# Attention warm-up in its own order: batch 0 prepared alone, batches 1 to 3 prepared between the first projections

**Trace summary.** One profiled execution on the slowest core, in us unless ns is written; L12 is line 12 of the kernel. 1 busy time (PEld: TensorE's weight loads), 2 busy tenths in 40 slices (PEclk: granted clock), 3 DMA queues, 4 the chain that ended last, 5 costly groups with the idle time before them and its releaser, 6 DMA issues. The chain is left out here.

```text
span 752.8 us, 13005 instructions
## 1 busy us (share of the span) xinstructions
PE 601.3 (80%) x3608; PEld 526.6 (70%) x3609; DVE 590.2 (78%) x1477; ACT 427.4 (57%) x1016; POOL 413.3 (55%) x474
## 2 busy tenths in 40 slices
PE   1369999999999999999998438872858329999980
PEld 0258999999999999999997337651646227788870
DVE  5848888988889888898889401999989846777866
ACT  2338888888888988888888302022111105555640
POOL 5536668767687567866666213847787407000073
PEclk9999999999999999999999959966967658999995
DMA  8057676668666785666663078352434215333376
GB/s 303 22 135 168 174 169 162 160 160 201 172 155 153 170 207 147 162 171 155 162 160 100 32 261 266 87 168 84 158 128 144 93 39 171 99 98 103 100 216 196
DMA packets 73484, 113.15 MB, mean 150 GB/s; under 512 B 8017, under 2 KB 47953, under 8 KB 72145
## 3 DMA queue, kind: packets, MB, share of 16 engines
q1 hardware_dynamic: 68480, 96.72, 48.1%
q0 software_dynamic: 2832, 13.63, 5.2%
q10 hardware_dynamic: 2112, 2.10, 0.8%
HBM read 39.28 MB, written 22.81 MB: 82 GB/s over the span
## 5 line engine op out<-in xcount | busy, mean ns | idle before, releaser
L323 POOL TENSOR_TENSOR sc<-sc,rc 128x128 f32<-128x128 f32 (+3 forms) x256 | 176.3, 720 | 113.7 <-DVE rc L623 113.7
L500 ACT ACTIVATE sc<-sc,nm 128x128 f32<-128x128 f32 (+3 forms) x256 | 140.6, 553 | 3.5 <-DVE nm L615 3.5
L603 DVE CUSTOM_DVE_ANT_0 sc<-sps,madd 128x512 f32<-128x512 f32 (+3 forms) x256 | 119.7, 487 | 28.8 <-PE sps L406 26.7
L629 DVE TENSOR_TENSOR pl<-tps,ph 128x512 fp32r<-128x512 f32 (+1 forms) x192 | 111.2, 593 | 11.9 <-ACT ph L511 11.8
L406 PE MATMUL sps<-kk,qq 128*128 128x128 f32 (+3 forms) x512 | 105.2, 327 | 0.0
L511 ACT ACTIVATE ph<-tps 128x512 fp32r<-128x512 f32 (+1 forms) x192 | 96.4, 520 | 11.7 <-PE tps L419 10.9
L419 PE MATMUL tps<-ident,sc 128*128 128x128 f32 x640 | 93.0, 275 | 5.7 <-DVE pl L629 3.1
L406 PEld LDWEIGHTS sps<-kk,qq 128*128 128x128 f32 x512 | 81.1, 190 | 8.7 <-DVE mx L603 0.4
L419 PEld LDWEIGHTS tps<-ident,sc 128*128 128x128 f32 x640 | 73.5, 140 | 13.8 <-POOL sc L323 4.6
L432 PE MATMUL zps<-ph,vv 128*128 128x512 f32 (+3 forms) x256 | 79.1, 320 | 1.3 <-DVE pl L629 1.3
L1133 ACT ACTIVATE wa<-ww 128x2048 f32<-128x2048 f32 x9 | 17.2, 1907 | 101.3 <-DMA ww<-in_w 69.7
(11 more groups left out here) (173 smaller groups left out, 1519.7 us busy)
## 6 DMA issues: line engine op xcount, KB each, us to landing
kk<-kqt SPq DMA_DIRECT2D x128, 256.0 KB, 4.4
qq<-kqt SPq DMA_DIRECT2D x128, 128.0 KB, 2.4
ww<-in_w POOLq DMA_DIRECT2D x9, 1024.0 KB, 6.1
zt<-zz SPq DMA_DIRECT2D x32, 256.0 KB, 2.8
zs<-zt SPq DMA_DIRECT2D x16, 512.0 KB, 4.0
hb<-rows_in SPq DMA_DIRECT2D x39, 128.0 KB, 2.0
rows_out<-yb SPq DMA_DIRECT2D x39, 128.0 KB, 1.7
rows_in<-zero SPq DMA_DIRECT2D x1, 2944.0 KB, 11.8
```

Of the source, the lines that this page charges most:

```text
L323: pool.tensor_tensor(e, e, rc[:, n % NSB, i:i + 1].to_broadcast([P, S_W[i]]), ALU.mult).then_inc(s_nrm, 1)
L500: last = act.activation(e, e, ACT.Exp, bias=nm[:, n % NSB, i:i + 1], scale=SCALE, accum_out=rs[:, n % NSB, i:i + 1])
L603: last = dve.tensor_tensor_reduce(out=sc[:, n % NSB, S_OFF[i]:S_OFF[i] + S_W[i]], in0=sps[:, where, col:col + S_W[i]], in1=madd[:, b, S_OF ...
L629: dve.tensor_tensor(pl[:, n % 2, o:o + w], tps[:, (n + m) % 2, 0:w], ph[:, n % 2, o:o + w].bitcast(F32), ALU.subtract).then_inc(s_pl[m], 1)
```

**Timings so far.**

- median of 3 runs: 758.22 us (756.61 to 759.15)
- profiled execution, its own time: 754.41 us
- its span in the profile: 752.8 us
- mean granted TensorE clock: 0.917
- PE busy over the span: 601.3 us (80%)
- DVE busy: 590.2 us (78%)
- ACT busy: 427.4 us (57%)
- POOL busy: 413.3 us (55%)

**Task.**

```python
x = x + L0_xattn(layernorm(x), ctx, ctx, mask, W_Q, W_K, W_V, W_O, b_Q, b_K, b_V, b_O)   # 16 heads of 64, causal
x = x + L0_ffn(layernorm(x), ...)                                                        # shared + 8 experts, top 1

# attention, B = 4, S = 512, D = 256
q = einsum('bpm,hmd->bphd', query_input, W_Q) + b_Q      # k and v alike, from ctx
attn_scores = einsum('bqhd,bkhd->bhqk', q, k) / 8
attn_scores = where(causal, attn_scores, -1e5) + additive_attention_mask
pattern = softmax(attn_scores)
z = einsum('bkhd,bhqk->bqhd', v, pattern)
```

**Patch.**

- The loads are issued in another order: `x` and context of batch 0, then the identity, the first key and query weights, the bias, `x` of batch 1, the value weights, context of batch 1, the mask of batch 0, `x` of batches 2 and 3, the mask of the other batches.
- Batch 0 alone is prepared before the first projections. Batches 1, 2 and 3 are normalised, transposed and split between the projections of units 0, 1 and 2. The projections wait for their own batch.
- The transposes of `x` use the PSUM tile `tps` instead of `pps`.
- The mask table is made for batch 0 in step -2 and for the rest in step -1. The maxima of the mask go into steps 1 to 3 of the first turn.
- `xin` and `cin` share the space of `ph`, `pl` and `zz` in place of that of other tiles, and the mask has space of its own.
- The steady steps are as before.

```diff
 @block.sync
-            sp.dma_start(ident[:], ident_d).then_inc(s_const, 16)
-            sp.dma_start(bias[:], bkq_d).then_inc(s_const, 16)
-            for b in range(B):
-                if b < 2:
-                    ... xin[:, b] ... cin[:, b]
-                if b == 0:
-                    ... wkq_raw ... wv_raw
...
+            rows_in(0)
+            sp.dma_start(cin[:, 0], ctx_t[:, :, 0:S]).then_inc(s_cin[0], 16)
+            sp.dma_start(ident[:], ident_d).then_inc(s_const, 16)
+            sp.dma_start(wkq_raw[:], wkq[0]).then_inc(s_wkq, 16)
+            sp.dma_start(bias[:], bkq_d).then_inc(s_const, 16)
+            rows_in(1)
+            sp.dma_start(wv_raw[:], wv[0]).then_inc(s_wv, 16)
+            sp.dma_start(cin[:, 1], ctx_t[:, :, S:2 * S]).then_inc(s_cin[1], 16)
+            sp.dma_start(maskb[:, 0], mask[0]).then_inc(s_mask, 16)
+            rows_in(2)
+            rows_in(3)
+            sp.dma_start(maskb[:, 1:], mask[1:].rearrange("b p n -> p b n")).then_inc(s_later, 16)
             for b in range(2, B):
                 sp.wait_ge(s_clo, b - 1)
                 sp.dma_start(cin[:, b % 2], ctx_t[:, :, b * S:(b + 1) * S]).then_inc(s_cin[b % 2], 16)
 @block.gpsimd
+            def first_steps(p, go):
+                if p == -3:
+                    power(0)
+                    context_low(0)
+                    split_kq(0, 0, 0)
+                    power(1)
+                    split_kq(0, 0, 1)
+                    split_v(0, 0)
+                    context_low(1)
+                    power(2)
+                if p == -1:
+                    go(probs, 1, EVEN)
+                go(values_high, 2)
+                go(values_low, 2)
+                if p == -2:
+                    context_low(2)
+                    power(3)
+                    diagonals(0, 1)
+                    context_low(3)
+                if p == -1:
+                    diagonals(1, B)
 @block.tensor
-            pe.wait_ge(s_xl, B)
-            pe.wait_ge(s_clo, B)
...
+                if turn == 0 and u < NU and c == 0:
+                    if which == K_:
+                        pe.wait_ge(s_clo, b + 1)
+                    if which == Q_:
+                        pe.wait_ge(s_xl, b + 1)
...
+            def first_steps(p, go):
+                if p == -3:
+                    normal_rows(0)
+                go(keys, 3)
+                go(queries, 3)
+                go(values, 3)
+                if p < -1:
+                    normal_rows(p + 4)
+                go(scores, 1, ODD, 3)
+                ...
+                if p == -2:
+                    normal_rows(3)
+                go(transposes, 1, EVEN, 0)
+                go(transposes, 1, EVEN, 1)
 @block.scalar
+                if p == -3:
+                    context_high(0)
+                    x_high(0)
+                go(values_copy, 2)
+                go(keys_high, 3)
+                go(queries_high, 3)
+                if p < -1:
+                    context_high(p + 4)
+                    x_high(p + 4)
+                if p == -2:
+                    act.wait_ge(s_mask, 16)
+                    mask_tiles(0, 1)
+                    context_high(3)
+                    x_high(3)
+                if p == -1:
+                    act.wait_ge(s_later, 16)
+                    mask_tiles(1, B)
 @block.vector
+                if p == -3:
+                    moments(0)
+                    normalise(0)
+                    moments(1)
+                    x_low(0)
+                    normalise(1)
+                go(keys_low, 3)
+                go(queries_low, 3)
+                if p < -1:
+                    moments(p + 5)
+                    x_low(p + 4)
+                    normalise(p + 5)
+                ...
+                if p == -2:
+                    x_low(3)
...
+                if turn == 0:
+                    mask_limits(p)          # the reduce at p = 1, three small maxima at 2, future at 3
```

More of the change, by code:

```diff
@@ L80, in attention_seen_keys @@
         ch, cl = sb("ch", [P, KT, T], F32R), sb("cl", [P, KT, T], F32R)
-        with nc.sbuf_tensor("xin", [P, B, QT, D], F32) as xin:
-            pass
         vv = sb("vv", [P, 2, QT * 4, 2 * DH], F32R)
-        with nc.sbuf_tensor("cin", [P, 2, KT, S], F32) as cin:
-            pass
         kqt = sb("kqt", [P, 2, 2, S], F32R)
         ident = sb("ident", [P, P])
-        with nc.sbuf_tensor("maskb", [P, B, S], F32) as maskb:
-            pass
-        vt = sb("vt", [P, B, S])
+        maskb = sb("maskb", [P, B, S])
+        vt = sb("vt", [P, 1, S])
         tilemax = sb("tilemax", [P, B, QT])
@@ L110, in attention_seen_keys @@
         rc = sb("rc", [P, NSB, QT])
+        with nc.sbuf_tensor("xin", [P, B, QT, D], F32) as xin, nc.sbuf_tensor("cin", [P, 2, KT, S], F32) as cin:
+            pass
         ph, pl = sb("ph", [P, 2, S_ALL], F32R), sb("pl", [P, 2, S_ALL], F32R)
@@ L122, in attention_seen_keys @@
         s_xin = [sem(f"s_xin{b}") for b in range(B)]
-        s_mask, s_fut, s_low, s_tile = sem("s_mask"), sem("s_fut"), sem("s_low"), sem("s_tile")
+        s_mask, s_later, s_fut, s_low, s_tile = (sem(n) for n in ("s_mask", "s_later", "s_fut", "s_low", "s_tile"))
         s_cin = [sem(f"s_cin{k}") for k in range(2)]
-        s_gp, s_tab, passed = sem("s_gp"), sem("s_tab"), sem("passed")
+        s_gp, s_tab = sem("s_gp"), sem("s_tab")
         s_bn, s_agg, s_ve, s_rstd, s_xn = (sem(n) for n in ("s_bn", "s_agg", "s_ve", "s_rstd", "s_xn"))
@@ L195, in _, with rows_in @@
         def _(sp):
+            def rows_in(b):
+                sp.dma_start(xin[:, b], x[b * S:(b + 1) * S, :].rearrange("(t p) d -> p t d", p=P)).then_inc(s_xin[b], 16)
+            rows_in(0)
+            sp.dma_start(cin[:, 0], ctx_t[:, :, 0:S]).then_inc(s_cin[0], 16)
             sp.dma_start(ident[:], ident_d).then_inc(s_const, 16)
+            sp.dma_start(wkq_raw[:], wkq[0]).then_inc(s_wkq, 16)
             sp.dma_start(bias[:], bkq_d).then_inc(s_const, 16)
-            for b in range(B):
-                if b < 2:
-                    sp.dma_start(xin[:, b], x[b * S:(b + 1) * S, :].rearrange("(t p) d -> p t d", p=P)).then_inc(s_xin[b], 16)
-                    sp.dma_start(cin[:, b], ctx_t[:, :, b * S:(b + 1) * S]).then_inc(s_cin[b], 16)
-                if b == 0:
[L203 to L207, removed]
+            rows_in(1)
[5 more added lines that the diff above has]
+            sp.dma_start(maskb[:, 1:], mask[1:].rearrange("b p n -> p b n")).then_inc(s_later, 16)
             for b in range(2, B):
@@ L287, in split_v, with diagonals @@
                 pool.tensor_tensor(wv_l[:], wv_raw[:], wv_h[:].bitcast(F32), ALU.subtract).then_inc(s_sv, 1)
-            pool.wait_ge(s_gp, 3)
[L290 to L305, removed]
+            def diagonals(first, end):
+                for i in range(QT):
+                    pool.wait_ge(s_tile, i + 1 if first == 0 else QT + i + 1)
+                    dg = madd[:, first:end, S_OFF[i] + P * i:S_OFF[i] + P * (i + 1)]
+                    pool.tensor_tensor(dg, dg, ignore[:].rearrange("p (o n) -> p o n", o=1).to_broadcast([P, end - first, P]), ALU.add).then_inc(s_tab, 1)
+            pool.wait_ge(s_gp, 3)
             def values_high(turn, u):
@@ L323, in probs @@
                     pool.tensor_tensor(e, e, rc[:, n % NSB, i:i + 1].to_broadcast([P, S_W[i]]), ALU.mult).then_inc(s_nrm, 1)
+            def first_steps(p, go):
[19 more added lines that the diff above has]
+                    diagonals(1, B)
             def step(turn, p, last):
                 go = pair(turn, p, last)
+                if turn == 0 and p < 0:
+                    first_steps(p, go)
+                    return
                 go(probs, 0, ODD)
@@ L342, in _, with normal_rows @@
             pe.wait_ge(s_const, 32)
-            for b in range(B):
+            def normal_rows(b):
                 pe.wait_ge(s_xn, 4 * (b + 1))
@@ L348, in _ @@
                     for t in range(QT):
-                        last = pe.transpose(pps[:, kt, t * P:(t + 1) * P], xin[:, b, t, kt * P:(kt + 1) * P], ident[:])
+                        last = pe.transpose(tps[:, kt, t * P:(t + 1) * P], xin[:, b, t, kt * P:(kt + 1) * P], ident[:])
                 last.then_inc(s_xt, 1)
-            pe.wait_ge(s_xl, B)
-            pe.wait_ge(s_clo, B)
             def project(turn, which, u):
@@ L410, in transposes @@
                 n = 2 * u + s
+                if turn == 0 and n == 0 and m == FIRST_T[s]:
+                    pe.wait_ge(s_xl, B)
                 if m == FIRST_T[s]:
@@ L434, in weighted @@
                 last.then_inc(s_z, 1)
+            def first_steps(p, go):
[7 more added lines that the diff above has]
+                go(scores, 1, ODD, 3)
+                go(scores, 2, EVEN, 0)
+                go(scores, 2, EVEN, 3)
+                go(scores, 2, EVEN, 2)
+                go(scores, 2, ODD, 0)
+                go(scores, 2, ODD, 2)
+                if p == -2:
+                    normal_rows(3)
```

(70 more changed lines are left out.)

**Predicted.** The prediction took the filling to be bound by VectorE, full from 20 to 30 us, and the steady steps by TensorE. An earlier first projection less three losses, 23 - 2 - 5 - 1 = 15 us, gave 743 us, range 736 to 751.

**Outcome.** Slower: a run takes 0.61% more time than it did.

The changed kernel takes 762.33 us (median of 7 runs, 758.89 to 765.07) against 758.75 us (7 runs) before, measured beside each other. The ratio is 1.0061, with a 95% interval of 1.0042 to 1.0080: about 4.6 us slower by the ratio (the two medians are 3.6 us apart). 15 us less had been forecast.

A forecast was written before the change was run, and what follows sets the result against it.

The forecast's parts named there:

- First projection at 13 to 15 us: At the start of the filling: with batch 0 prepared alone, the first projection comes some 23 us earlier than 37.12 us.
- The first store of the keys loses 2 us, behind the second context low part in the same queue: After the first projection: the store waits for that low part behind GpSimd's weight splits, at 20 to 21 us, not 18 to 19.
- The preparation of batches 1 to 3 costs 5 us: some 18 us of VectorE, less 10 that fall into waits: Between the filling steps: VectorE's moved preparation is partly absorbed where it did nothing, such as 45 to 50 us; 5 us lost.
- the sum: Over the filling: 23 - 2 - 5 - 1 = 15 us gained, with the output projection and feed-forward part starting earlier.
- The mask maxima cost 1 us net: In the steady steps: about 4.5 us of VectorE pushes in where it has 10% to spare; 1 us net lost.
- The steady steps stay as they are, so that a lead at their start is kept in full: From 66.41 us on: TensorE is busy without a gap, so time won ahead of that point is won in full.
- The rival with 761 us: Filling steps: four engines' interleaved lists wait for each other, first steady projection at 66 us, maxima add 3 us; slower, chance 0.03.
- The forecast of 743 us: Whole kernel: 743 us predicted, range 736 to 751 us, with chance 0.93 of being faster by over 0.3%.

**Why the prediction was wrong.**

A unit is a pair of heads of one batch, and each unit sends its keys from one tile to another once, here called the store of the keys. That repeated event serves as the ruler: the lead is by how much the changed kernel reaches it earlier than the kernel before.

- **First projection at 13 to 15 us.** Right: 13.51 us, 23.6 us earlier than before. What it waited for last was GpSimd's split of the key weights (1.62 us), and not the normalised `x`.
- **The first store of the keys loses 2 us, behind the second context low part in the same queue.** The mechanism was right, the term too small: store and projection are 9.5 us apart, against 5.6 before, so 4.0 us, not 2. VectorE had finished the low keys of unit 0 at 19.3 us; the store went out at 23.05, behind the load of the last context, which was allowed once GpSimd had finished the second low part at 22.4. Another 2.0 us of the lead went into the wait for this store, which was in no term.
- **The preparation of batches 1 to 3 costs 5 us: some 18 us of VectorE, less 10 that fall into waits.** This step failed. It counted the busy time of one engine (about 21 us by the rows, not 18) and set it against idle time, as if work could flow into any gap. An engine takes its list in order, and here four lists hold such pieces. Measured, the lead shrank from 19.6 us at the first store of the keys to 17.6 at the second, 7.5 at the third and nothing at the fourth. The pieces have names: VectorE did the low part of batch 2 and the normalisation of batch 3 (39.10 to 44.0 us) while unit 0's scores waited, and TensorE stood idle 5.34 us behind it; ScalarE took the exponentials at 55.69 us although their maxima were ready at 45.9; GpSimd took the second head's probabilities at 66.69 us, behind 3.88 us of diagonals.
- **The main cause of the measured outcome is this place in the lists.** With the same operations in another order (mask table, mask maxima, unit 0's maxima and its first exponentials earlier, batch 3 later, the first store ahead of the last context) the kernel took 746.12 us, ratio 0.9848 (0.9819 to 0.9878) to the kernel before, against 762.33 us, ratio 1.0061 (1.0042 to 1.0080), for the change.
- **The mask table was not in the sum at all, and it is the largest piece that was tested alone.** It is 5.2 us of ScalarE and 5.6 us of GpSimd that the change moves from in front of the filling into its last two steps. With the table alone made earlier, where both engines wait for the first store of the keys, the kernel took 752.48 us, ratio 0.9929 (0.9909 to 0.9949): 1.3% or 10 us between two kernels with the same work. With only ScalarE's half of it moved it took 756.85 us, ratio 0.9991 (0.9966 to 1.0017). Some of the 10 us is TensorE's clock, which was 0.50 from 60 to 65 us in the changed kernel and 1.00 with the table earlier. The table doesn't explain the largest loss of lead, 10.1 us between the second store and the third: the third store stayed at 53.35 us with the table alone moved, and it was at 54.45 with the first exponentials alone and at 54.19 with the mask maxima alone. It came at 45.72 only where batch 3, unit 0's maxima and the first store were moved too; what each of these three is worth was not tested.
- **The mask maxima cost 1 us net.** Under-sized: the step in which the reduce stands (from the fourth store to the fifth) was 14.46 us long against 11.65 before. With the maxima put where VectorE is idle it was 12.56 us, so 1.9 of the 2.8 us are theirs; the kernel took 758.39 us, ratio 1.0008 (0.9990 to 1.0027).
- **The steady steps stay as they are, so that a lead at their start is kept in full.** Right: 11.5 us a step in both, which also clears the new places of the buffers there. A lag is kept in full too.
- **The rival with 761 us: the lists wait for each other until the first steady projection comes at 66 us again, and the maxima add 3 us.** This is what happened (65.01 us, 2.8 us, 762.33 us); it was given a chance of 0.03. The profile before already held the grounds for more: between the stores every engine had gaps, 45 to 50 us for instance, which says that this stretch is a chain from engine to engine and not the load of one.
- **The forecast of 743 us.** It was wrong for this order of the lists. That the order with everything moved comes about 3 us from it shows that such a gain was to be had, not that the sum was right: of the lead of 23.2 us at the first store that kernel kept 10.2 at the ninth.

The Trainium skill, page "Trainium Architecture — The Big Picture", section "Inside one NeuronCore", says that each engine has its own instruction stream and that the streams meet only through semaphores. The traces agree: none of the pieces above depends on unit 0 or is needed by it, and it waited for them only because of their place in the list (exponentials at 55.69 us, and at 46.80 us with nothing but their place changed).

**What to carry to other kernels.**

When preparation is interleaved with the filling of a pipeline, list for every engine which pieces come to stand in front of the oldest unit's next operation; each costs its length there, whatever the busy shares say, and the pieces on several engines must all go before the gain shows. Put them where the engines wait for the same transfer, and prepare what is needed last as late as its reader allows. Follow one repeated event (here the store of the keys) through both traces: it shows in which step a lead is lost.

**What the runs showed of the hardware.**

- With only ScalarE's copies of the mask table moved, a hole of 3.71 us in TensorE's work was followed by matmuls at a granted clock of 0.50, that is 1.2 GHz, and a delay of 3.9 us grew to 5.6 us. In the changed kernel a hole of 4.15 us was followed by 0.50 from 60 to 65 us. The Trainium skill, page "Trainium Architecture — The Big Picture", section "What this means for kernel authors", says that TensorE runs at 1.2 or 2.4 GHz by its recent activity; the rows agree.
- The normalisation of one batch (four operations of VectorE) took 1.38 us where GpSimd did nothing or only its power operation beside it, and 3.63, 5.90, 4.02 and 3.77 us beside GpSimd's splits, context low parts and diagonals. In the kernel with batch 3 later it took 1.37 us at 39.51 us, when GpSimd was idle, against 3.77 in the changed kernel, where this piece stood in front of unit 0's maxima. The same piece at almost the same time gives the closest comparison: the normalisation of batch 2 took 1.38 us at 24.59 us with GpSimd idle (only ScalarE's copies moved), 2.46 us at 24.20 us beside GpSimd's low part of the values (changed kernel), and 3.01 us at 24.54 us beside its diagonals (whole table moved). The Trainium skill, page "Trainium Architecture — The Big Picture", section "What this means for kernel authors", says that VectorE and GpSimd share a pair of ports under an exclusive lock; that fits, and no run here separates it from another cause.
